# Ordering each token's two experts by number, and gathering the lower ones before the last expert has finished

## The diff under test

The two choices of a token, which were in order of their logits, are put in order of expert number: `pick[0]` is rewritten with the lower number and `pick[1]` with the higher, by four more VectorE operations behind the shift of the logits. Two different experts cannot both be the last one, so the lower choice never needs expert 15. The stores up to the first one in the loop of expert 15, which holds the last block of expert 14, count on `y_out`, the later ones on `last_out`; GpSimd starts the five gathers of the lower choices when `y_out` is complete, and the five of the higher ones when `last_out` is. VectorE adds all five lower rows first, then the higher ones. The first up-projection no longer waits for the bias copies. A one-element subtraction gives GpSimd the number of blocks of expert 15.

```diff
-            def store_block(i):
+            def store_block(i, landed):
                 sp.wait_ge(y_ready, i + 2)
                 sp.dma_start(slot_rows[bass.ds(i * SUB, SUB), :].rearrange("t (j c) -> j t c", j=COLS),
-                             ysb[:, bass.ds(i, 1), :].rearrange("p o c -> p (o c)")).then_inc(y_out, 16)
+                             ysb[:, bass.ds(i, 1), :].rearrange("p o c -> p (o c)")).then_inc(landed, 16)
...
-                with sp.Fori(first, end) as i:
-                    store_block(i)
+                if e < EXPERTS - 1:
+                    with sp.Fori(first, end) as i:
+                        store_block(i, y_out)
+                else:
+                    store_block(first, y_out)
+                    with sp.Fori(first + 1, end) as i:
+                        store_block(i, last_out)
...
-            store_block(end)
+            store_block(end, last_out)
...
-            _, end = tiles_of(pool, EXPERTS - 1)
-            pool.wait_ge(y_out, end * 16 + 16)
+            first, _ = tiles_of(pool, EXPERTS - 1)
+            pool.wait_ge(last_counted, 1)
+            blocks = pool.value_load(lastn[0:1, 0:1], min_val=FEWEST, max_val=SUBTILES)
+
+            def gather(k):
+                for t in range(RT):
+                    nc.gpsimd.indirect_dma_start(
+                        out=(got, got2)[k][0:ROWS[t], t, :], out_offset=None, in_=slot_rows,
+                        in_offset=bass.IndirectOffsetOnAxis(slot[0:ROWS[t], k, t:t + 1], 0)
+                    ).then_inc(gathered[t][k], 16)
+
+            pool.wait_ge(y_out, first * 16 + 16)
             pool.sem_inc(rows_stored, 1)
             pool.wait_ge(rows_stored, 1)
-            for t in range(RT):
-                for k, g in enumerate((got, got2)):
-                    nc.gpsimd.indirect_dma_start(
-                        out=g[0:ROWS[t], t, :], out_offset=None, in_=slot_rows,
-                        in_offset=bass.IndirectOffsetOnAxis(slot[0:ROWS[t], k, t:t + 1], 0)
-                    ).then_inc(gathered[t][k], 16)
+            gather(0)
+            pool.wait_ge(last_out, blocks * 16)
+            pool.sem_inc(rows_stored, 1)
+            pool.wait_ge(rows_stored, 2)
+            gather(1)
...
-            pe.wait_ge(v_read, VNUM["bias", 1] + 1)
             pe.wait_ge(a_read, len(AJOBS))
...
             then(nc.vector.tensor_tensor(prob[:, :, :], logits, each(red[:, 0, :]), ALU.subtract))
             dve.sem_inc(shifted, 1)
+            for k, op in enumerate((ALU.min, ALU.max)):
+                then(nc.vector.tensor_tensor(chosen[:, k, :], red[:, 2, :], red[:, 3, :], op))
+                then(nc.vector.tensor_tensor(pick[:, k, :, :], iota, each(chosen[:, k, :]), ALU.is_equal))
             b = take(("count",))
...
+                nc.vector.tensor_tensor(lastn[:, :], starts[:, EXPERTS:EXPERTS + 1], starts[:, EXPERTS - 1:EXPERTS],
+                                        ALU.subtract).then_inc(last_counted, 1)
             dve.wait_ge(exped, 1)
...
                                                     op0=ALU.mult, op1=ALU.add))
+            for t in range(RT):
+                rows = base[0:ROWS[t], t, :]
                 dve.wait_ge(gathered[t][1], 16)
```

More of the change, by code:

```diff
@@ L260, in vit_tower_kernel @@
         pick = sb("pick", [P, 2, RT, EXPERTS])
+        chosen = sb("chosen", [P, 2, RT])
         both = sb("both", [P, RT, EXPERTS], BF16)
@@ L280, in vit_tower_kernel @@
         starts = sb("starts", [1, EXPERTS + 1], I32)
+        lastn = sb("lastn", [1, 1], I32)
         zerot = sb("zerot", [P, D])
@@ L357, in vit_tower_kernel @@
         y_out = sem("y_out")
+        last_out = sem("last_out")
+        last_counted = sem("last_counted")
         rows_stored = sem("rows_stored")
@@ L1411, in _ @@
                                            in1=below[:, :], op0=ALU.is_ge, op1=ALU.mult).then_inc(member_ready, 1)
+            with nc.allow_low_precision(reason="a whole number below 128"):
+                nc.vector.tensor_tensor(lastn[:, :], starts[:, EXPERTS:EXPERTS + 1], starts[:, EXPERTS - 1:EXPERTS],
+                                        ALU.subtract).then_inc(last_counted, 1)
             dve.wait_ge(exped, 1)
```

## The computation

```python
logits = einsum('bsd,de->bse', tensor, Wr) + br
probs = softmax(logits)
topv, topi = top_k(probs, 2)
gate = sum(one_hot(topi, 16) * topv[..., None], axis=-2)
h = relu(einsum('bsd,edh->bseh', tensor, W1) + b1)      # hidden 1024
y = einsum('bseh,ehm->bsem', h, W2) + b2
out = einsum('bse,bsem->bsm', gate, y)                  # added to the residual
```

## The kernel as it stood

| | us or share |
|---|---|
| median of three runs | 334.42 |
| profiled execution | 332.83 |
| its span in the trace | 331.0 |
| TensorE busy | 288.9 (87%) |
| VectorE busy | 175.2 (53%) |
| GpSimd busy | 106.0 (32%) |
| of that, the ten last gathers (L518) | 9.4, 944 ns each |
| DMA queues of the engines | 40.6% of 16 engines' span |

### Its profile

How to read it: one execution, slowest core, us unless ns; L and a number is a source line. 1 busy time by engine, 2 the same in 40 slices (tenths; PEclk the granted TensorE clock), 3 DMA queues, 4 the chain that set the end, 5 groups by cost and what they waited for, 6 DMA issues and landing times.

```text
span 331.0 us, 9149 instructions
## 1 busy us (share of the span) xinstructions
PE 288.9 (87%) x3259; PEld 189.6 (57%) x3259; DVE 175.2 (53%) x437; ACT 114.4 (35%) x298; POOL 106.0 (32%) x117
## 2 busy tenths in 40 slices
PE   4999979999999999999999279999999999997400
PEld 3866668745566777777778155555555555554300
DVE  0200885668837746243513745666766666664440
ACT  1012247956551351154405203343344333333000
POOL 4000010424450002041000077777777770000550
PEclk9999999969999999999995558999999999999555
DMA  7992000000099930000283213998965898710240
GB/s 238 378 409 105 0 0 2 3 1 2 2 346 409 397 135 1 0 0 2 52 306 148 75 24 74 366 384 280 329 197 190 284 288 291 272 30 19 72 143 10
DMA packets 25596, 51.85 MB, mean 157 GB/s; under 512 B 9201, under 2 KB 14223, under 8 KB 25311
## 3 DMA queue, kind: packets, MB, share of 16 engines
q1 hardware_dynamic: 22974, 48.07, 40.6%
q0 software_dynamic: 2592, 3.38, 4.0%
HBM read 46.27 MB, written 5.18 MB: 155 GB/s over the span
## 4 chain that ended last, share of the span: by engine, by line
PE 76%; DVE 11%; issue 3%; POOL 3%; DMA 2%; ACT 2%; SPq 0%; DVEq 0%; ACTq 0%; POOLq 0%
PE bank L552 22%; PE bank L905 15%; PE bank L923 14%; PE bank L673 3%; DVE rstd L1160 3%; PE bank L595 3%; PE bank L697 3%; POOL mid L518 2%; PE bank L787 2%; PE bank L655 2%; PE bank L913 2%; PE bank L790 1%; PE bank L668 1%; PE bank L710 1%; PE bank L894 1%
## 5 line engine op out<-in xcount | busy, mean ns | idle before, releaser
L500 POOL DMA_INDIRECT front<-x_rows,source x66 | 63.7, 965 | 53.8 <-DVEq L1405 34.0
L905 PE MATMUL bank<-wexp,keym 128*32 128x256 f32 x592 | 41.0, 396 | 2.9 <-DVE bias L1439 1.1
L552 PE MATMUL bank<-flows,front 128*128 128x296 f32 x144 | 39.0, 417 | 2.4 <-DVE rot L1202 1.1
L923 PE MATMUL bank<-wexp,keym 128*32 128x256 f32 x592 | 40.5, 390 | 0.0
L1126 ACT ACTIVATE keym<-keym 128x256 f32<-128x256 f32 x52 | 21.7, 417 | 48.8 <-DVE keym L1451 43.9
L552 PEld LDWEIGHTS bank<-flows,front 128*128 128x128 f32 x144 | 26.8, 190 | 12.4 <-DVE rot L1202 1.6
L905 PEld LDWEIGHTS bank<-wexp,keym 128*32 128x32 f32 x592 | 17.4, 112 | 21.7 <-DVE keym L1448 8.0
L1425 DVE STREAM_TRANSPOSE keym<-keym 128x64 f32<-128x64 f32 x53 | 13.0, 245 | 30.9 <-PE bank L905 21.2
L1451 DVE TENSOR_TENSOR keym<-keym,bias 128x256 f32<-128x256 f32 x52 | 22.2, 426 | 7.4
L1431 DVE COPY keym<-bank 128x256 f32<-128x256 f32 x53 | 22.1, 418 | 2.2 <-PE bank L923 2.2
L518 POOL DMA_INDIRECT mid<-slot_rows,slot x10 | 9.4, 944 | 37.5 <-POOLq L514 34.8
(11 more groups left out here) (183 smaller groups left out, 462.1 us busy)
## 6 DMA issues: line engine op xcount, KB each, us to landing
wexp<-in_experts SPq DMA_DIRECT2D x12, 2048.0 KB, 13.6
front<-in_experts SPq DMA_DIRECT2D x2, 2048.0 KB
mid<-in_experts SPq DMA_DIRECT2D x2, 2048.0 KB, 8.3
slot_rows<-zerot SPq DMA_DIRECT2D x1, 2176.0 KB, 23.1
mid<-in_patches SPq DMA_DIRECT2D x2, 888.0 KB, 9.1
slot_rows<-flows SPq DMA_DIRECT2D x53, 32.0 KB
front<-x_rows,source POOLq DMA_INDIRECT x66, 4.0
front<-in_inproj_w SPq DMA_DIRECT2D x1, 1024.0 KB
```

The source lines that it names most:

```text
L500: nc.gpsimd.indirect_dma_start(out=xs[:, n, :], out_offset=None, in_=x_chunks, in_offset=bass.IndirectOffsetOnAxis(source[:, n:n + 1], 0)) ...
L552: mm = nc.tensor.matmul(dst, l, r, start=k == 0, stop=k == len(pairs) - 1)
L905: mm = nc.tensor.matmul(up_bank[j * SUB:(j + 1) * SUB, 0:CH], xsT_now[:, k * SUB:(k + 1) * SUB], w1[:, k, j * CH:(j + 1) * CH], start=k == ...
L923: mm = nc.tensor.matmul(part_bank[j * SUB:(j + 1) * SUB, 0:D], hidT[:, m * SUB:(m + 1) * SUB], w2[:, m, :], start=x == 0, stop=x == HB // ...
```

## A guess before measuring

The prediction took GpSimd's row of ten last gathers to bound the end: 334.4 us, less 3.4 for their earlier start, plus 0.75 for added routing operations, less 0.8 for the freed up-projection, gives 331.0 us, range 329.3 to 333.2.

## On the chip

Run time went down by 0.8%.

The changed kernel takes 331.24 us (median of 10 runs, 329.62 to 332.83); the kernel before, in ten runs, 333.76 us. The ratio is 0.992, 95% interval 0.989 to 0.995: about 2.7 us less (2.5 us between the medians), of 3.4 that were expected. The profiled execution took 330.13 us.

The account below looks back on a forecast made before the run.

Parts of the forecast that it names:

- Where the release falls: End of the kernel: early store at about 301.9 us, so the first gather moves forward some 3.4 us, to about 304.8.
- Ten gathers in an unbroken row: GpSimd at the end: higher gathers follow the lower without a break, ten still take 11.3 us, last begins about 316.0.
- VectorE's additions of the lower rows: VectorE at the end: these additions fit in before the higher rows land; no size of its own.
- The way to the other side: Early gathers and last two stores hold each other up, freed up-projection waits elsewhere: 335.2 us; slower by over 1% 0.05.
- The landing of the last gather: Behind the last gather: landing, last addition, output and a fixed tail follow; the sum has no term for a change there.
- The start of the expert stage: Routing and first up-projection: four added VectorE operations cost about 0.75 us, the up-projection's lost idle time brings 0.8; these cancel.
- The sum: Whole kernel: 334.4 - 3.4 + 0.75 - 0.8 = 331.0 us; faster by over 1% 0.49, within 1% 0.46.

## Afterwards

### Why the prediction was right, and where a term was off

**The main cause: the first of the ten last gathers starts 3.3 us earlier against the last block.** Before, it started 3.32 us after the last block's copy out of PSUM (304.83 to 308.15 us); after, 0.05 us (304.89 to 304.94). With the lower gathers held until the last store, and the rest of the change left in, the distance was 3.33 us again and the kernel took 333.63 us, 1.001 of the kernel before (0.999 to 1.003), where the full change gives 0.992 (0.989 to 0.995). The gain hangs on the early release; the rest of the change by itself makes no difference that stands out of the interval.

**Where the release falls: right.** The prediction read from SyncE's load of the last loop bounds (300.8 us) that the last expert has two blocks only, put the early store at 301.9 us and the first gather at 304.8. It came at 304.94 us, and SyncE's store of that block begins at 301.98 us in the trace. This also says how much there was to win: the two stores behind the early one, the last expert's share of the loop. The prediction's own times, 301.9 and 305.2 us for the early and the last store, lie 3.3 us apart, while its sum took 3.4; measured against the last block's copy it was 3.27. The early store began 0.76 us after the start of its block's copy, the next two 0.43 and 0.42 us after theirs. That fits the prediction's reading that this one had to wait for the load of the loop bounds; whether the 0.3 us could be had by loading them sooner was not tried.

**Ten gathers in an unbroken row: right.** They started at 304.94 to 316.23 us, 11.29 us, against 11.27 before. The second release cost nothing, because the last store, which begins at 305.31 us, was done long before the sixth gather began at 311.18 us. VectorE's additions of the lower rows fitted in as foreseen: the last of them ended at 313.07 us, and the first higher row came at 314.02. The way to the other side, in which the last two stores and the first gathers hold each other up, did not happen: the two stores' transfers took 0.59 and 0.57 us, against 0.60 and 0.57 before.

**The landing of the last gather: the term that was left out.** The sum took it for granted that everything behind the last gather stays as it was. It grew from 2.64 us (319.42 to 322.06) to 3.13 us (316.23 to 319.36), and so 3.2 us at the gathers became 2.7 us at the last addition, as much as the spans of the two traces differ by (331.0 and 328.3 us). The packed outputs are the reason: before, gathers of first and second choices alternated, so the additions that finish a group of tokens, and its output with them, came every 1.8 to 2.9 us; now all lower rows come first and the five outputs follow each other every 1.1 to 1.5 us, between the landings of the last gathers. With the late release but the new order the landing took 3.16 us; with the outputs held back until the last addition 2.54 us. Each of these is one trace, but they agree: from the start of the first gather to the last addition it took 13.91 and 13.94 us in the two that kept the alternating order and 13.93 in the one with the outputs held, against 14.42, 14.42 and 14.43 us in the three with packed outputs. The page "DMA: Bandwidth & Descriptors" of the Trainium skill says, in "Issuing engines are not separate DMA queues", that DMAs started by different engines run on the same 16 DMA engines and interleave. The 0.5 us fit that; the interleaving itself was not looked at in these traces. Holding the outputs is no cure: the last addition came 13.97 instead of 14.47 us after the last block's copy, but from it to the end of the trace, with five transfers together, it took 10.9 us instead of 8.9.

**The start of the expert stage: the cancelling was right, both sizes were low.** Four operations of VectorE before the count were to cost 0.75 us and the freed first up-projection to bring 0.8. Measured from the reciprocal ahead of the routing to the first up-projection, the ordering costs 0.92 us (with the wait kept) and the missing wait brings 1.19 us (taken alone out of the kernel before) or 1.16 (in the changed kernel): a lead of 0.24 us for both. The wait had stood for all of the 1.12 us idle time before that matmul. That most of such a shift does not reach the end of the loop, the prediction did not see.

**What becomes of that lead: the loop takes most of it back; why stays open.** Counted from the reciprocal, taking the wait out brought 0.32 us at the last block's copy of the 1.19 us at the first up-projection when done alone (125.65 to 125.33 us), and 0.50 of 1.16 in the changed kernel (126.32 to 125.82). A shift of another origin shrinks alike: in three traces of kernels that are the same program up to the last block, TensorE's granted clock went from its lower to its upper level 21.6, 22.2 and 24.0 us after the reciprocal; the second copy of the loop came after 23.08, 23.39 and 24.18 us, the last after 125.82, 126.00 and 126.10. So 1.10 us were left at 0.28. That is also the size of what is left of the wait, which single traces therefore cannot settle, and neither do the times: the wait taken out alone gave a ratio of 1.000 (0.997 to 1.003), where 1.2 us carried to the end would be 0.996; put back, it gave 0.9945 against 0.992, intervals overlapping. What in the loop takes the shifts up, no run shows.

**The sum.** 334.4 us less 3.4 was predicted at 331.0, and 331.24 us was measured, inside the range of 329.3 to 333.2. That they lie so close is in part luck: the sum started from the median of three runs of the kernel before, 334.42 us, where ten runs gave 333.76; from there the same terms come to 330.3. The gain was smaller than forecast: 2.7 us by the ratio, 2.5 between the medians, against 3.45 in the sum. In the two traces the account closes: the first gather starts 3.27 us sooner behind the last block's copy, that copy itself comes 0.06 us later, from the first gather to the last addition it takes 0.51 us more, and behind the start of the last addition 8.9 us in both; together 2.70 us, as the spans of 331.0 and 328.3 us differ.

### What to carry to other kernels

When a row of transfers at the end waits for the last result, ask which of them need it: sorting the sources so that half of them cannot touch the last stage let the row start earlier by the distance between the two stores that release it, here 3.3 us. Check that the row then runs through without a break, and that what is finished behind it does not come out packed onto the transfers that still count: here that took 0.5 us of 3.3 back. A lead won ahead of a long loop has to be looked for at the loop's end, not at its start: here, in single traces, 0.3 to 0.5 us were left of 1.2.

### What was not expected of the hardware

TensorE's granted clock at the end differs between traces of nearly the same work. In the windows view (stretch: length, then busy us and instructions of PE, PEld, DVE, ACT, POOL, then the granted clock as a share of full speed, DMA share, GB/s), before:

```profile
306.00:309.00 3.00, 2.43 (x7) 2.02 (x8) 1.45 (x5) 0.00 (x0) 0.85 (x1) 0.69 0.06 14
```

in the changed kernel:

```profile
306.00:309.00 3.00, 2.36 (x10) 1.69 (x10) 2.28 (x6) 0.00 (x0) 2.19 (x3) 1.00 0.34 98
```

and in the changed kernel with TensorE's wait for the bias copies put back:

```profile
306.00:309.00 3.00, 2.35 (x9) 1.45 (x7) 1.04 (x3) 0.00 (x0) 2.33 (x3) 0.50 0.35 98
```

The ten matmuls on the output biases begin in this stretch. In the three traces the clock went from its upper level (2.4 GHz) to its lower one (1.2 GHz, granted 0.50) within it, only behind it (0.65 on the mean of 309 to 312 us), and ahead of it (0.95 from 303 to 306), though TensorE had been busy 1.84, 1.90 and 1.91 of the 3 us before it. The ten matmuls took 4.60 us in the third trace, at the lower clock, and 2.39 in the second, at the upper one. VectorE's additions of these biases ended at 312.6 us instead of 309.5 (7.2 instead of 4.6 us behind the last block's copy), and the additions of the lower choices' rows came later:

```profile
312.54 2.55 DVE L1494 SCALAR_TENSOR_TENSOR mid<-mid,gsel 128x256 f32<-128x256 f32 x5
315.12 0.48 DVE L1500 SCALAR_TENSOR_TENSOR mid<-mid,gsel 128x256 f32<-128x256 f32 x1
```

is the timeline of the third: the five lower additions and the first higher one run back to back, with no wait for a gather. From the next addition on VectorE waits for gathers again, so the end did not move (14.47 us from the last block to the last addition in both). In such an execution there is little room left: were the gathers released any earlier, this chain on VectorE would be the next bound. That was not tried.

The gathers took 2.5 to 3.3 us from issue to landing in the changed kernel. The Trainium skill's page "DMA: Bandwidth & Descriptors", in "Anatomy of one DMA — SWDGE (gpsimd) path", gives about 2.0 us as the fixed cost of a DMA on this path, with a part that grows with its size on top. The shortest distance here, 2.54 us from the start of the last gather to its addition with the outputs held, is 0.5 us more; 0.90 us of it is GpSimd's own instruction, and no run tells how much of that belongs to the fixed cost.
